# A fused graph network and attention kernel: the adjacency mask on sixteen 32x32 tiles of the array, and a last group in halves

**Profile.** How to read it: one execution, slowest core, us unless ns; L and a number is a source line. 1 busy time by engine, 2 the same in 40 slices (tenths; PEclk the granted TensorE clock), 3 DMA queues, 4 the chain that set the end, 5 groups by cost and what they waited for, 6 DMA issues and landing times.

```text
span 492.1 us, 9492 instructions
## 1 busy us (share of the span) xinstructions
PE 461.4 (94%) x3268; PEld 372.3 (76%) x3268; DVE 361.7 (73%) x777; ACT 372.0 (76%) x1000; POOL 219.7 (45%) x245
## 2 busy tenths in 40 slices
PE   5999999989999999999999999979999999999952
PEld 4998899867777899999888787857666767676641
DVE  1578877877777777777665578567898899888545
ACT  2498888886686666676756745598999999999980
POOL 0014343463353533343422132321588788867671
PEclk9999999999999999999999999999999999999985
DMA  4422111100000000000000001000012211300102
GB/s 135 123 82 70 44 43 43 43 0 1 1 2 0 0 2 0 1 0 2 0 1 0 0 23 43 1 22 23 24 44 74 60 45 45 88 23 23 44 23 64
DMA packets 30010, 15.50 MB, mean 32 GB/s; under 512 B 1008, under 2 KB 29968, under 8 KB 29968
## 3 DMA queue, kind: packets, MB, share of 16 engines
q1 hardware_dynamic: 29616, 14.81, 10.6%
q10 hardware_dynamic: 352, 0.15, 0.1%
HBM read 10.76 MB, written 4.19 MB: 30 GB/s over the span
## 4 chain that ended last, share of the span: by engine, by line
PE 80%; ACT 11%; DVE 4%; issue 3%; DMA 1%; POOL 0%; POOLq 0%; ACTq 0%; SPq 0%; DVEq 0%
PE bank L539 16%; PE bank L540 16%; PE bank L541 16%; ACT probs L956 7%; PE bank L762 4%; PE bank L748 3%; PE bank L550 3%; PE bank L572 3%; PE bank L775 3%; PE bank L704 3%; PE bank L560 3%; PE bank L723 2%; PE bank L712 2%; PE bank L682 2%; PE bank L737 2%
## 5 line engine op out<-in xcount | busy, mean ns | idle before, releaser
L922 ACT ACTIVATE gate<-bank,gate_bias 128x512 f32<-128x512 f32 (+1 forms) x182 | 113.6, 666 | 21.8 <-PE bank L541 20.7
L956 ACT ACTIVATE probs<-bank,neg_max 128x128 f32<-128x128 f32 x256 | 91.4, 384 | 7.6 <-DVE neg_max L1124 7.1
L460 POOL TENSOR_TENSOR cell<-gate,cell 128x512 f32<-128x512 f32 (+1 forms) x32 | 42.4, 1326 | 84.4 <-ACT gate L922 84.2
L539 PE MATMUL bank<-state_hi,wih_lo 128*128 128x512 f32 (+1 forms) x182 | 71.4, 392 | 0.6 <-ACT gate L922 0.6
L541 PE MATMUL bank<-state_hi,wih_hi 128*128 128x512 f32 (+1 forms) x182 | 70.9, 390 | 0.0
L540 PE MATMUL bank<-state_lo,wih_hi 128*128 128x512 f32 (+1 forms) x182 | 70.9, 390 | 0.0
L925 ACT ACTIVATE cell_tanh<-cell 128x512 f32<-128x512 f32 (+1 forms) x50 | 30.6, 613 | 49.8 <-DVE cell L1107 44.1
L956 ACT ACTIVATION_READ_ACCUMULATOR probs<-bank,neg_max 128x1 f32 x256 | 57.0, 223 | 0.0
L539 PE MATMUL bank<-hid_hi,whh_lo 128*128 128x512 f32 (+1 forms) x128 | 49.8, 389 | 0.2 <-DVE hid_lo L1118 0.2
L540 PE MATMUL bank<-hid_lo,whh_hi 128*128 128x512 f32 (+1 forms) x128 | 49.1, 383 | 0.0
L541 PE MATMUL bank<-hid_hi,whh_hi 128*128 128x512 f32 (+1 forms) x128 | 48.9, 382 | 0.0
(11 more groups left out here) (119 smaller groups left out, 1054.8 us busy)
## 6 DMA issues: line engine op xcount, KB each, us to landing
xr<-in_x SPq DMA_DIRECT2D x32, 256.0 KB, 2.9
out_dram<-res SPq DMA_DIRECT2D x16, 256.0 KB, 2.4
w_raw<-in_L_gnn_Wih SPq DMA_DIRECT2D x4, 256.0 KB, 3.7
w_raw<-in_L_gnn_Whh SPq DMA_DIRECT2D x3, 256.0 KB, 3.4
wqkv<-in_L_gnn_W SPq DMA_DIRECT2D x1, 192.0 KB, 3.3
wg<-in_L_gnn_Wg ACTq DMA_DIRECT2D x2, 64.0 KB, 2.7
bg_rows<-in_L_gnn_bg SPq DMA_DIRECT2D x2, 64.0 KB, 5.1
adj_nat<-in_adj SPq DMA_DIRECT2D x1, 64.0 KB, 2.0
```

Of the source, the lines that this page charges most:

```text
L460: pool.tensor_tensor(c, columns(gate[j.turn][GATE_F], j.p), c, ALU.mult).then_inc(kept_done, 1)
L539: pe.matmul(out_bank, lo, x_hi, start=first, stop=False)
L922: act.activation(columns(gate[j.turn][k], p), columns(bank[:, j.banks + k, :], p), GATE_FUNCTION[k], bias=gate_bias[:, 4 * (p - 1) + k:4 * ...
L956: e = act.activation(probs[h][:, b, :], bank[:, S_BANK[h], batch(b)], ACT.Exp, bias=neg_max[:, h, b:b + 1], accum_out=den[q][:, b * HEADS ...
```

**Old kernel.**

| | before |
|---|---|
| time, median of 3 | 494.19 us |
| the profiled execution's own time | 494.7 us |
| its span in the trace | 492.1 us |
| TensorE busy | 461.4 us (94%) |
| ScalarE busy | 372.0 us (76%) |
| VectorE busy | 361.7 us (73%) |
| GpSimd busy | 219.7 us (45%) |
| ScalarE busy from 360 to 440 us | 76.4 of 80 us |
| TensorE clock granted from 475 to 492 us | 0.56 |

**Computes.**

```python
x = _layernorm(x + _L0_gnn_ref(x, adj, ...), axis=-1)      # x: 64 x 128 x 128
x = _layernorm(x + _L1_gnn_ref(x, L1_gnn_W, adj), axis=-1)
...
qkv = h @ W
qkv = qkv.reshape(Bn, Nn, 3, H, HEAD_DIM).transpose(2, 0, 3, 1, 4)   # H = 4, HEAD_DIM = 32
q, k, v = (qkv[0], qkv[1], qkv[2])
mask = jnp.where(adj == 0, -jnp.inf, 0.0)
scores = jnp.einsum('bhid,bhjd->bhij', q, k) / np.sqrt(HEAD_DIM) + mask
attn = jax.nn.softmax(scores, axis=-1)
out = jnp.einsum('bhij,bhjd->bhid', attn, v)
```

**Patch.** The mask is no longer one matmul of the full array per head. It is kept in four copies, the copy of head h with its rows moved down by 32 h; six more loads bring the moved adjacency into the not yet used state buffer, where the LSTM biases now lie too, and GpSimd compares them. Sixteen matmuls of 32x32 tiles then write the four banks, all in one place ahead of the scores, when all four heads' exponentials of the group before are done. For the last group three of the four copies of turned probabilities go from ScalarE to VectorE; its values, the copy of its outputs, their turning, scaling, statistics, normalisation and store go in two halves; the values of the last two groups get banks of their own; and VectorE also normalises group 13, in a new order of its work for the last group.

```diff
-        mask = sb(ctx, "mask", [P, 1, P], BF16)
+        mask = sb(ctx, "mask", [P, HEADS, P], BF16)
...
-        b_raw = sb(gcn_mem, "b_raw", [4 * MAX_SKIP, 2, P])
+        SHIFTED = (HEADS - 1) * P // BATCH
+        adj_shifted = state[:, 0:SHIFTED, :].rearrange("k t b -> k (t b)").rearrange("k (h j) -> k h j", j=P)
+        b_raw = state[0:4 * MAX_SKIP, SHIFTED:SHIFTED + 4, :].rearrange("k t b -> k (t b)").rearrange("k (n j) -> k n j", n=2)
...
+        def added_by_vector(g):
             return g >= GROUPS - 2
+        def normalised_by_vector(g):
+            return g >= GROUPS - 3
+        def columns_of(half):
+            return slice(half.start * P, half.stop * P)
...
+            for h in range(1, HEADS):
+                shift = h * HEAD_DIM
+                sp.dma_start(adj_shifted[shift:P, h - 1, :], adj[0:P - shift]).then_inc(shifted_in, 16)
+                sp.dma_start(adj_shifted[0:shift, h - 1, :], adj[P - shift:P]).then_inc(shifted_in, 16)
...
-            store(GROUPS - 1, 1)
-            for q in range(2):
-                sp.wait_ge(stored[q], 16 * GROUPS // 2)
+            for i, half in enumerate(HALVES):
+                sp.wait_ge(res_done, LAST + 1 + i)
+                sp.dma_start(out_groups[LAST][:, half, :], res[1][:, half, :]).then_inc(stored[1], 16)
+            sp.wait_ge(stored[0], 16 * GROUPS // 2)
+            sp.wait_ge(stored[1], 16 * (GROUPS // 2 + 1))
...
+            pool.wait_ge(shifted_in, 16 * 2 * (HEADS - 1))
+            pool.tensor_scalar(mask[:, 1:HEADS, :], adj_shifted, 0.0, MASKED, ALU.is_equal, ALU.mult).then_inc(mask_made, 1)
...
+                if g == LAST:
+                    for i, half in enumerate(HALVES):
+                        pool.wait_ge(mv2_done, g + 1 + i)
+                        pool.tensor_tensor(var2[q][:, half], mv2[q][:, half, 1], eps[:, half], ALU.add).then_inc(var2_done, 1)
+                        pool.wait_ge(var2_done, g + 1 + i)
+                        pool.tensor_tensor(rstd2[q][:, half], var2[q][:, half], minus_half[:, half], ALU.pow).then_inc(rstd2_done, 1)
+                    return
...
-            def masks(g, h):
+            def masks(g):
                 if not exists(g):
                     return
                 if g == 0:
-                    pe.wait_ge(gate_done, ALL_GATES - HEADS + 1 + gates_of(1).index(S_BANK[h] - 4))
-                    pe.wait_ge(mask_made, 1)
+                    pe.wait_ge(gate_done, ALL_GATES)
+                    pe.wait_ge(mask_made, 2)
                     pe.wait_ge(ident_bf_made, 1)
                 else:
-                    pe.wait_ge(exp_done, (g - 1) * HEADS + h + 1)
-                pe.matmul(bank[:, S_BANK[h], :].rearrange("i (b j) -> i b j", b=GB), ident_bf[:],
-                          mask[:].to_broadcast([P, GB, P]), start=True, stop=False)
+                    pe.wait_ge(exp_done, g * HEADS)
+                for c in range(HEADS):
+                    for h in range(HEADS):
+                        rows = head((h + c) % HEADS)
+                        pe.matmul(bank[head(c), S_BANK[h], :].rearrange("i (b j) -> i b j", b=GB), ident_bf[rows, rows],
+                                  mask[rows, h:h + 1, :].to_broadcast([HEAD_DIM, GB, P]), start=True, stop=False)
...
-                pe.wait_ge(v_done, min(g + 3, GROUPS))
-                if g + 2 >= GROUPS:
-                    reach(pe, scaled_done, g)
-                for b in range(GB):
+                if g < GROUPS - 2:
+                    pe.wait_ge(v_done, g + 3)
+                if g == LAST:
+                    pe.wait_ge(oT_done, g)
+                for b in range(GB):
+                    out_bank = VALUE_BANK if g < GROUPS - 2 else TOKEN_BANK if g < LAST else LAST_T_BANK[b // 2]
                     for h in range(HEADS):
-                        mm = pe.matmul(bank[head(h), VALUE_BANK, batch(b)], v[g % 3][:, b, head(h)], probsT[:, h, batch(b)],
+                        mm = pe.matmul(bank[head(h), out_bank, batch(b)], v[g % 3][:, b, head(h)], probsT[:, h, batch(b)],
                                        start=True, stop=True)
-                mm.then_inc(pv_mm, 1)
+                    if b == GB - 1 or (g == LAST and b == GB // 2 - 1):
+                        mm.then_inc(pv_mm, 1)
             def turn_outputs(g, q):
                 if not exists(g):
                     return
-                pe.wait_ge(oT_done, g + 1)
-                for b in range(GB):
-                    mm = pe.transpose(bank[:, VALUE_BANK, batch(b)], oT[q][:, batch(b)], ident[:])
-                mm.then_inc(o_mm, 1)
+                for b in range(GB):
+                    if b == 0 or (g == LAST and b == GB // 2):
+                        pe.wait_ge(oT_done, g + 1 + b * 2 // GB)
+                    if b == 0 and g >= GROUPS - 2:
+                        pe.wait_ge(scaled_done, g)
+                    out_bank = VALUE_BANK if g < LAST else LAST_BANK[b // 2]
+                    mm = pe.transpose(bank[:, out_bank, batch(b)], oT[q][:, batch(b)], ident[:])
+                    if b == GB - 1 or (g == LAST and b == GB // 2 - 1):
+                        mm.then_inc(o_mm, 1)
...
-            for h in range(HEADS):
-                masks(0, h)
+            masks(0)
...
                 piece_v(g + 1, r)
-                masks(g + 1, 0)
                 piece_q(g + 1, r)
                 turn_probs(g, 0)
                 values(g - 1, r)
                 turn_probs(g, 1)
-                masks(g + 1, 1)
                 turn_x1(g + 2, q)
                 turn_probs(g, 2)
-                masks(g + 1, 2)
-                masks(g + 1, 3)
+                masks(g + 1)
                 scores(g + 1, r)
                 turn_states(g + 4, q)
                 turn_probs(g, 3)
...
+                reach(act, o_mm, g - 1)
+                if g == LAST:
+                    for i, half in enumerate(HALVES):
+                        act.wait_ge(pv_mm, g + 1 + i)
+                        act.copy(oT[q][:, columns_of(half)], bank[:, LAST_T_BANK[i], columns_of(half)]).then_inc(oT_done, 1)
+                    return
                 act.wait_ge(pv_mm, g + 1)
-                reach(act, o_mm, g - 1)
-                act.copy(oT[q][:], bank[:, VALUE_BANK, :]).then_inc(oT_done, 1)
+                out_bank = VALUE_BANK if g < GROUPS - 2 else TOKEN_BANK
+                act.copy(oT[q][:], bank[:, out_bank, :]).then_inc(oT_done, 1)
...
+                if not exists(g) or (g == LAST and h < HEADS - 1):
...
+                if isinstance(g, int) and g == 0:
+                    dve.wait_ge(mask_made, 2)
+                    dve.wait_ge(bias_sum, 1)
...
+            def last_copy_pT(g, h):
+                dve.wait_ge(pT_done, g * HEADS + h)
+                dve.wait_ge(pT_mm, g * HEADS + h + 1)
+                dve.wait_ge(pv_mm, g)
+                dve.tensor_copy(probsT[:, h, :], bank[:, PT_BANK[h % 2], :]).then_inc(pT_done, 1)
+            def last_half(g, q, i, half):
+                dve.wait_ge(o_mm, g + 1 + i)
+                if i == 0:
+                    dve.wait_ge(rden_done, g + 1)
+                    dve.wait_ge(res_done, g - 1)
+                heads = slice(half.start * HEADS, half.stop * HEADS)
+                dve.tensor_tensor(z[q][:, half, :].rearrange("t b (h d) -> t (b h) d", h=HEADS),
+                                  bank[:, LAST_BANK[i], columns_of(half)].rearrange("t (c d) -> t c d", d=HEAD_DIM),
+                                  rden[q][:, heads, :].to_broadcast([P, GB * HEADS // 2, HEAD_DIM]), ALU.mult).then_inc(scaled_done, 1)
+                dve.wait_ge(scaled_done, g + 1 + i)
+                dve.tensor_tensor(z[q][:, half, :], z[q][:, half, :], x1_of(g)[:, half, :], ALU.add).then_inc(z_done, 1)
+                dve.wait_ge(z_done, g + 1 + i)
+                for b in range(half.start, half.stop):
+                    last = dve.bn_stats(stats2[q][:, b, :], z[q][:, b, :])
+                last.then_inc(bn2_done, 1)
+                dve.wait_ge(bn2_done, g + 1 + i)
+                for b in range(half.start, half.stop):
+                    last = dve.bn_aggr(mv2[q][:, b, :], stats2[q][:, b, :])
+                last.then_inc(mv2_done, 1)
+            def last_half_norm2(g, q, i, half):
+                dve.wait_ge(rstd2_done, g + 1 + i)
+                if i == 0:
+                    dve.wait_ge(stored[q], g * 8 - 8 * q)
+                for b in range(half.start, half.stop):
+                    last = dve.tensor_scalar(res[q][:, b, :], z[q][:, b, :], mv2[q][:, b, 0:1], rstd2[q][:, b:b + 1],
+                                             ALU.subtract, ALU.mult)
+                last.then_inc(res_done, 1)
+            def last_bodies():
+                g, q, r = LAST, 1, 0
+                scale(g - 2, q)
+                for h in range(1, HEADS):
+                    maximum(g, h)
+                last_copy_pT(g, 0)
+                stats_2(g - 2, q)
+                mean_var_2(g - 2, q)
+                last_copy_pT(g, 1)
```

(43 more changed lines are left out.)

**Predicted.** ScalarE was taken to set the attention's pace, through a short loop at each group boundary. With -3.4 us at the end and +0.7 us for masks, some -2.7 to -3.2 us, it forecast 491.2 us, between 488.0 and 495.5 us.

**After the run.** New time over old: 0.9931, so faster.

The changed kernel takes 489.55 us (median of 5 runs, 489.45 to 491.68) against 494.19 us before (median of 5 runs, 492.44 to 495.01); the ratio of the runs is 0.9931, with a 95% interval of 0.9906 to 0.9957, that is 2.1 to 4.6 us less.

The account below looks back on a forecast made before the run.

Parts of the forecast that it names:

- The masks: At each group boundary: sixteen tiles take 0.3 to 0.45 us, losing nothing to 0.1 us per group, about 0.7 us over 15.
- the open point: In the mask block: if the sixteen tiles run side by side, one stream of 512 columns plus fifteen short issues, 0.3 to 0.45 us.
- the strongest way to a slower kernel: Mask block: only four tiles at a time, 0.55 us more per group, some 8 us, 499 us; slower by over 0.5%: 0.14.
- The front: Ahead of the attention: the six loads have slack, queuing behind transfers that are not waited for; no cost was put on them.
- The end: Last groups, after the steady loop: an earlier first scale and filled VectorE waits together save 3.4 us.
- The earlier scale of group 14: At the end: the first scale, at 478.93 us before, comes about 1 us earlier, since ScalarE loses copies.
- VectorE's two waits for GpSimd's root: At the end, groups 14 and 15: halves and the new order fill nearly all of both waits, about 2.4 us.

**Why the prediction was right.**

**The main cause.** The kernel is faster because of its end, the last group and what follows it, and not because of the smaller mask matmuls. From that group's first exponential to the end of the span the kernel took 22.49 us before and 18.95 us after, 3.54 us less: 1.39 us by an earlier start of group 14's scale, 1.68 us from there to the last instruction, 0.47 us in the last store. With the old masks put back and only the end changed, that stretch took 18.99 us and the kernel 490.26 us (ratio 0.9935); with nothing but the sixteen tiles put into the kernel before it took 22.58 us and the kernel 493.1 us (ratio 0.9997).

**The masks: right in mechanism and size.** The prediction said that ScalarE sets the pace of the groups, that the mask is paid only inside the loop from a group's last exponential over mask, scores and maximum to the next exponential, and that sixteen tiles side by side would cost 0 to 0.1 us more per group. They hold the scores back for 0.37 us instead of 0.32 us, ScalarE's wait rose from 0.41 to 0.45 us, and 14 groups took 0.72 us more. TensorE's busy time fell by 7.8 us over the span, but only about 6 us of that is the tiles': with the tiles alone it fell by 5.8 us (461.4 to 455.6 us), and with the changed end alone by 1.7 us. None of the 5.8 us came out of the time: that work lay beside a ScalarE that was busy for 19.1 of every 20 us.

That the tiles do run side by side was the open point, and the strongest way to a slower kernel. With the same sixteen matmuls on four 32x32 places of the array instead of sixteen, the block took 1.00 us, each group 0.64 us more, and the kernel 501.1 us, where the prediction had put such a case at 499 us. The Trainium skill, "TensorEngine Tiling (Array Packing)", section "Key Properties", says that different tiles can load weights and multiply in parallel; the 0.37 us against 1.00 us here agree.

**The front: right.** The prediction said that the six loads of the moved adjacency have slack, and they cost nothing that can be seen. In one execution of each, the kernel with the old masks and without the loads came to group 1's first exponential at 334.88 us, the changed kernel at 334.79 us.

**The end: right in mechanism, its terms mis-sized.** 3.4 us was forecast and 3.54 us measured; that the sum came out so closely is partly luck, as errors of the terms cancelled.

- The earlier scale of group 14 (VectorE's multiplication of its turned outputs by the reciprocal softmax sums) was put at 1 us, without a working, because ScalarE loses copies. It measured 1.39 us. With the three copies back on ScalarE the scale fell back to 9.31 us behind the first exponential of group 15, from 7.93 us, and the last instruction came 1.43 us later.
- Filling VectorE's two waits for GpSimd's root (the reciprocal square root of the layer norm), "in halves and in the new order", was put at 2.4 us. The waits did shrink by nearly that, from 2.83 to 0.60 us, but the stretch from group 14's scale to the last instruction only by 1.68 us (10.43 to 8.75 us), since the prediction priced the more and shorter instructions of the halves at nothing. The halves were not needed for it: with the last group in one piece that stretch is 7.83 us, with 0.41 us of waits left, since group 14's normalisation (1.1 us) covers GpSimd's 1.0 us. The halves give 0.92 us of that back, in instructions of half the size and a last wait of 0.60 us. The new order also needs group 15's outputs early: they were turned by 483.51 us before (4.58 us behind the start of group 14's scale) and by 480.44 us after (1.66 us behind it), as group 15's values no longer wait for that scale to free a bank, and as TensorE's clock stayed up. No run has the new order with the old bank, so how the 2.6 us (10.43 to 7.83 us) divide between order and banks is not shown.
- The last store was not counted. With half the bytes behind the last normalisation it shortens by 0.47 us (2.74 to 2.27 us). So the halves as such lose about 0.45 us here (18.49 us for the whole piece against 18.95 us); the times alone, 489.11 and 489.55 us, cannot show that.

**The median came out 1.6 us lower than the 491.2 us forecast**, inside the range, and this is luck of the sample. The forecast was about 3 us less. The medians differ by 4.6 us, but the profiled executions by 2.3 us, and the interval of the ratio allows 2.1 to 4.6 us. Profiled executions with the same front part by about 2 us within the first 17 us, and a median of five falls into one bunch or the other: the kernel before, measured again beside later runs, took 493.56 us (median of 19) and 492.49 us (median of 8) instead of 494.19 us.

**What to carry to other kernels.**

Price a cheaper instruction by the loop it stands in: 5.8 us of TensorE work saved by the tiles were worth nothing, while 0.05 us inside the loop from exponential to exponential was paid 14 times. At the end of a software pipeline, look first for an engine that still does the steady stage's share: three copies moved to an idle engine gave 1.4 us, and normalising the group before while another engine makes the last group's root, with banks that let the last group's outputs come early, gave 2.6 us (10.43 to 7.83 us). Splitting the last group is a separate question: it shortens the last store, but half-sized instructions cost more than half (next section), and by the traces it lost about 0.45 us more here than it won.

**What the runs showed of the hardware.**

**Half-sized instructions cost more than half.** For group 15 in one piece and in halves, VectorE's scale took 0.66 us for 512 elements and 0.39 to 0.42 us for 256, its sum with the residual 0.69 and 0.42 to 0.43 us; GpSimd's root took 1.01 us for four columns and 0.70 us for two.

**Moving the copies also kept TensorE's clock up.** The same stretches of both kernels, the kernel before first: window in us, its length, busy time of TensorE, of its weight loads, VectorE, ScalarE and GpSimd (instructions in brackets), granted clock, share of the DMA engines, GB/s:

```profile
476.00:478.00 2.00, 1.04 (x5) 0.67 (x6) 0.25 (x1) 1.98 (x6) 1.90 (x4) 0.80 0.44 128
478.00:480.00 2.00, 1.12 (x12) 0.75 (x14) 1.04 (x2) 0.33 (x1) 1.52 (x2) 0.50 0.00 0
480.00:482.00 2.00, 1.70 (x32) 1.24 (x24) 1.60 (x9) 0.24 (x1) 0.20 (x1) 0.50 0.45 131
```

```profile
476.00:478.00 2.00, 1.26 (x12) 0.95 (x10) 1.80 (x6) 1.73 (x8) 1.48 (x3) 1.00 0.38 110
478.00:480.00 2.00, 1.69 (x37) 1.01 (x35) 1.97 (x6) 1.12 (x3) 0.00 (x0) 1.00 0.23 68
480.00:482.00 2.00, 0.44 (x3) 0.20 (x2) 1.90 (x11) 0.00 (x0) 0.38 (x2) 1.00 0.29 83
```

The TensorE rows of the timeline of the kernel before ahead of that fall and behind it:

```profile
475.01 0.63 PE L762 MATMUL bank<-ident,probs 128*128 128x128 f32 x4 [1.30 <-ACT probsT L965]
476.89 0.81 PE L762 MATMUL bank<-ident,probs 128*128 128x128 f32 x4 [1.25 <-ACT probsT L965]
477.77 1.12 PE L784 MATMUL bank<-ident,oT 128*128 128x128 f32 x4
479.77 1.93 PE L775 MATMUL bank<-probsT,v 128*32 128x128 f32 x32 [0.88 <-DVE z L1199]
```

TensorE stood idle for 1.30 and 1.25 us behind ScalarE's copies, and its clock fell to 1.2 GHz (granted 0.50): group 14's outputs took 1.12 us to turn and group 15's values 1.93 us. With the copies on VectorE the clock stayed at 2.4 GHz (granted 1.00) to the end of TensorE's work, and the same work took 0.64 and 1.08 us; with the copies back on ScalarE it fell again (granted 0.75 from 474 to 476 us and 0.50 from there on), and the outputs took 1.11 us.

The clock is not what brought the earlier scale of group 14. ScalarE's copy of that group's outputs, the step ahead of their turning, before and after:

```profile
477.00 0.72 ACT L946 COPY oT<-bank 128x512 f32<-128x512 f32 x1
```

```profile
476.83 0.69 ACT L991 COPY oT<-bank 128x512 f32<-128x512 f32 x1
```

It starts 7.39 us behind group 15's first exponential before and 5.98 us after, so the whole gain of 1.4 us is there ahead of the turning. From this copy to the scale pass 1.93 us before and 1.95 us after: the 0.5 us that the faster turning saves is not won, since VectorE, at group 13's normalisation and group 15's reciprocal sums, takes up the scale only 0.55 us after the outputs are turned.

**Where executions part.** In the changed kernel's profiled execution eight matmuls of the graph stage took 1.91 us at 9.88 us and 1.06 us from 17.25 us on. In the execution with the copies back on ScalarE they took 1.46 us at 9.93 us and 1.06 us already at 15.15 us, and it stayed about 2 us ahead up to the attention (group 1's first exponential at 332.70 us against 334.79 us). The execution with the last group in one piece was ahead in the same way (332.75 us); the profiled execution of the kernel before was not (1.06 us from 16.80 us on), so it and the changed kernel's are alike in this. The granted clock reads 1.00 from 5 to 19 us in the early and in the late ones, so the records do not say why. These runs edit only the end of the kernel, so the difference is not the edit's.
